# Key terms of the next cross attention computed in the last head of the current one

## Chip, cores and metric

One core of a Trainium2 chip. The metric is the device time in microseconds of one launch; lower is better. Before the change three runs gave 4591.18 to 4597.89 us, median 4594.65.

## The reference

Four transformer layers run one after the other over `x`, with a second input `ctx_1024` (the context) that is constant:

```python
x = _L0_xattn_ref(x, ctx_1024, ...)               # windowed self attention, feed-forward
x = _L1_xattn_ref(x, ctx_1024, ...)               # cross attention, gelu feed-forward
x = _L2_xattn_ref(x, ctx_1024, ctx_1024, ...)     # cross attention, layer norm
x = _L3_xattn_ref(x, ctx_1024, mask_1x1xSxS_bk0, ...)  # masked self, cross attention, feed-forward

# each cross attention, 16 heads of 8 dimensions, 1024 queries, 6404 keys:
q = (x @ Wq + bq).reshape(b, t, 16, 8)
k = (inp @ Wk + bk).reshape(b, s, 16, 8)
v = (inp @ Wv + bv).reshape(b, s, 16, 8)
attn = softmax(einsum('bthd,bshd->bhts', q, k) / sqrt(8))
out = einsum('bhts,bshd->bthd', attn, v) @ Wo + bo
```

The keys and values of all three cross attentions depend on `ctx_1024` and weights alone, the queries on the running `x`.

## The kernel before, in words

The program is a chain of phases. Each phase opens a block in which the engines run side by side with semaphores between them; at its end all engines meet, and POOL clears the phase's semaphores. A cross attention (`attend` in `program`) has four phases.

`query_terms` projects the queries and splits each fp32 value into three bf16 terms (high, middle, low), which SP stores to `q_parts` in device memory.

`key_terms` (L1191 on) does the same for the keys. It goes over 13 chunks of 512 context columns (the last has 260). TensorE multiplies in fp32 (L1217), ScalarE writes the high term (L1232, or L1234 with a bias), VectorE the rest (L1252, L1254), ScalarE the middle term (L1224), VectorE the low term (L1243); SP stores the three terms to `k_parts` (L1274), with three buffers in turn. SP's queue begins with twelve loads of the query terms from `q_parts` into `qb` (L1266), 8 rows each. POOL meanwhile fills rows 32 to 63 and 96 to 127 of the key ring with ones (L1209); row 48 and its twin must stay ones.

`cross_attention` (L1331 on) has a ring of three heads' keys (`KRING`) in `kb`. SP loads a head's keys with six transfers (L1372; 24, 16 and 8 rows for either half of the queries), two heads ahead, then the negated maxima of a head as an extra row of the queries (L1380), and stores a head's sums to `o_whole` (L1385). Head 0 first gets its row maxima alone: TensorE writes scores into `mxb` (L1420), VectorE reduces them (L1537), 52 units a head, with the value projections of the context between them (L1430). After that the program is a list of `NOPS` = 1077 operations, in turn of two score tiles and of one. For each, TensorE computes scores in `sc` (L1446, three banks), ScalarE takes exponentials (L1518), and TensorE adds the products with the values to `acc` (L1473), in step with the maxima of the following head. A score operation waits for the exponential two operations ahead:

```python
def score_op(n):
    if n >= 2:
        pe.wait_ge(exp_ready, n - 1)
```

In the last head, number 15, there is no following head, so no unit of maxima is left. `take_values` (L1548) copies a head's sums once all its value products are done. The phase ends when both `o_stored` semaphores say that the stores have landed.

`cross_output` then reads the sums back and divides. Between the second and the third cross attention stands the masked self attention, which uses the first 3,072 columns of the key ring (`clear_self_rows`, `self_attention`).

## Time and profile before

| what | value |
|---|---|
| median of 3 runs | 4594.65 us |
| the profiled execution's own time | 4605.47 us |
| its span on the core | 4603.5 us |
| TensorE matmul busy | 3836.9 us (83%) |
| VectorE busy | 3455.6 us (75%) |
| ScalarE busy | 2867.1 us (62%) |
| GpSimd busy | 258.4 us (6%) |
| mean granted TensorE clock | 0.878 |

The profile is of one execution. PE is TensorE, PEld its weight loads, DVE VectorE, ACT ScalarE, POOL GpSimd, SPq the issues of SP's DMA queue. A busy share is an average over stages with different limits. "idle before <-" names what an engine waited for. Granted clock 1.00 is 2.4 GHz and 0.50 is 1.2 GHz.

### The profile page before, as it was taken

The numbers are of one execution on the slowest core, as the hardware profiler recorded it, in microseconds if no ns is written. First come the engines' busy times: TensorE is split into PE (matmuls) and PEld (weight loads), VectorE is DVE, ScalarE is ACT, GpSimd is POOL, SyncE is SP. The second block draws the span as 40 slices with busy tenths as digits, with TensorE's granted clock in tenths as the row PEclk, the third lists the DMA queues.
The fourth block names the chain that finished last, engine by engine and source line by source line (L and its number), as shares of the span: only waits on it lengthen the run. The fifth ranks groups of instructions, "written<-read, shape, count | busy, mean of one in ns | idle before, by whom it ended". The sixth has DMA issues, their size and how long they took to land. (4 is left out here: it accounts for less than half of the span.)

```text
span 4603.5 us, 83947 instructions
## 1 busy us (share of the span) xinstructions
PE 3836.9 (83%) x34296; PEld 1292.0 (28%) x34358; DVE 3455.6 (75%) x3306; ACT 2867.1 (62%) x4073; POOL 258.4 (6%) x183
## 2 busy tenths in 40 slices
PE   6897489999999965899999999389838999999996
PEld 2564122222222212222222222145412222222221
DVE  4332389989989715989999895489839999998981
ACT  0332147778877841678778788245424777877884
POOL 3000100000000010000000000234310000000000
PEclk9556679999999985899999999699957999999998
DMA  2000401111111013111111100200040111011100
GB/s 87 1 0 0 85 12 25 25 25 18 20 25 25 4 32 69 24 25 17 22 25 25 23 15 4 52 13 5 3 85 12 25 25 25 15 24 25 25 4 20
DMA packets 54250, 113.98 MB, mean 25 GB/s; under 512 B 9424, under 2 KB 44368, under 8 KB 48912
## 3 DMA queue, kind: packets, MB, share of 16 engines
q1 hardware_dynamic: 53904, 109.09, 13.4%
q8 instruction: 251, 4.11, 0.4%
q14 instruction: 95, 0.78, 0.1%
HBM read 83.46 MB, written 25.50 MB: 24 GB/s over the span
## 5 line engine op out<-in xcount | busy, mean ns | idle before, releaser
L1537 DVE TENSOR_REDUCE chunk_max<-max_scores 128x2 f32<-128x1024 f32 (+1 forms) x2496 | 2801.3, 1179 | 325.4 <-PE max_scores L1420 304.6
L1518 ACT ACTIVATE probs<-scores 128x512 f32<-128x512 f32 (+1 forms) x3231 | 2475.9, 809 | 664.0 <-PE scores L1446 634.3
L1473 PE MATMUL values_sum<-probs,values 128*9 128x256 f32 x19584 | 1402.7, 392 | 1.7 <-ACT probs L1518 1.7
L1446 PE MATMUL scores<-queries,key_ring 49*128 49x512 bf16 x4800 | 1251.4, 392 | 80.7 <-ACT probs L1518 48.9
L1420 PE MATMUL max_scores<-key_ring,queries 48*128 48x512 bf16 (+1 forms) x4992 | 949.7, 396 | 246.5 <-DVE chunk_max L1537 195.0
L1473 PEld LDWEIGHTS values_sum<-probs,values 128*9 128x9 f32 x19584 | 383.8, 90 | 852.9 <-issue 575.3
L1446 PEld LDWEIGHTS scores<-queries,key_ring 49*128 49x128 bf16 x4800 | 309.8, 94 | 912.3 <-ACT probs L1518 762.3
L1420 PEld LDWEIGHTS max_scores<-key_ring,queries 48*128 48x128 bf16 x4992 | 245.6, 95 | 681.9 <-DVE chunk_max L1537 618.8
L1059 ACT ACTIVATE probs<-scores 128x512 f32<-128x512 f32 x256 | 138.4, 592 | 106.1 <-PE scores L1011 106.1
L1085 DVE TENSOR_REDUCE chunk_max<-max_scores 128x1024 f32 (+1 forms) x128 | 154.9, 1213 | 21.4 <-PE max_scores L967 21.3
L1548 DVE COPY values_sum_s<-values_sum 128x256 f32<-128x256 f32 x48 | 20.0, 416 | 187.7 <-PE values_sum L1473 187.7
L1499 ACT ACTIVATE values<-scores 128x512 f32<-128x512 f32 (+2 forms) x45 | 25.1, 564 | 209.7 <-PE scores L1430 196.6
L1217 PE MATMUL k_product<-context,squares 128*128 128x512 f32 (+1 forms) x78 | 59.7, 907 | 108.4 <-DVE k_rest L1254 56.4
L1076 POOL TENSOR_TENSOR probs_low<-probs 128x512 bf16<-128x512 f32 (+1 forms) x128 | 135.6, 1060 | 189.0 <-ACT probs L1059 189.0
L1108 DVE TENSOR_TENSOR probs_low<-probs 128x512 bf16<-128x512 f32 x128 | 142.3, 1113 | 1.2 <-ACT probs L1059 1.2
L1209 POOL MEMSET key_ring<- 32x9606 f32 x6 | 48.6, 8098 | 1567.3 <-POOLq L120 1567.1
L611 ACT ACTIVATE pt_tokens_s<-pt_tokens 128x512 f32<-128x512 f32 x32 | 19.1, 597 | 182.6 <-PE pt_extra L533 182.6
L967 PE MATMUL max_scores<-mask_query_key,ident_b 128*128 128x512 bf16 x256 | 97.8, 382 | 31.2 <-DMA key_ring<-k_self 30.6
L1430 PE MATMUL scores<-squares,context 128*128 128x128 f32 x288 | 70.0, 426 | 43.0 <-DVE values_sum L1550 43.0
L575 DVE RECIPROCAL inverse<-total 128x8 f32<-128x8 f32 x16 | 3.2, 203 | 129.6 <-ACT probs L603 129.6
L1011 PE MATMUL scores<-mask_key_query,ident_b 128*128 128x512 bf16 x256 | 96.8, 378 | 4.4 <-ACT queries L1047 0.9
L965 PE MATMUL max_scores<-key_ring,queries 128*128 (+1 forms) x242 | 92.6, 382 | 1.7 <-DVE chunk_max L1085 1.3
(179 smaller groups left out, 2054.3 us busy)
## 6 DMA issues: line engine op xcount, KB each, us to landing
key_ring<-k_parts SPq DMA_DIRECT2D x96, 300.2 KB
key_ring<-k_parts SPq DMA_DIRECT2D x96, 200.1 KB
k_parts<-k_part SPq DMA_DIRECT2D x108, 128.0 KB, 2.3
key_ring<-k_parts SPq DMA_DIRECT2D x96, 100.1 KB
o_whole<-values_sum_s SPq DMA_DIRECT2D x48, 128.0 KB, 9.2
queries<-q_parts SPq DMA_DIRECT2D x36, 128.0 KB
context<-in_ctx_t SPq DMA_DIRECT2D x1, 3202.0 KB, 17.0
q_parts<-q_part SPq DMA_DIRECT2D x12, 256.0 KB, 2.8
```

The costliest lines, as they stand in the source:

```text
L965: mm = pe.matmul(out, qb[:, bass.ds(qof + t * P, P)], kb[:, bass.ds(kof, cw)], start=True, stop=False)
L967: mm = pe.matmul(out, k.ident_b[:], mask[0][:, bass.ds(i * cw + t * nk, cw)], start=False, stop=True)
L1011: mm = pe.matmul(sc_bank[c][0:tk, :], k.ident_b[:], mask[1][:, bass.ds((i * TPI + j) * N + c * HALF, HALF)], start=False, stop=True)
L1059: act.activation(pr[0:tk, 2 * j + c, :], sc_bank[c][0:tk, :], ACT.Exp).then_inc(exp_ready, 1)
L1076: pool.tensor_tensor(pr_low[0:tk, 2 * j, 0:mine], pr[0:tk, 2 * j, 0:mine], high(2 * j, 0, mine), ALU.subtract).then_inc(low_pool, 1)
L1085: dve.tensor_reduce(mx[:, bass.ds(slot * (ni * QT) + i * QT + 2 * u, 2)], mx_bank[u % 2][:, :, 0:cw], AX.X, ALU.max).then_inc(max_taken, 1)
L1108: dve.tensor_tensor(pr_low[0:tk, half, 0:HALF], pr[0:tk, half, 0:HALF], high(half, 0, HALF), ALU.subtract).then_inc(low_dve, 1)
L1420: mm = pe.matmul(mxb[:, w % 2, half, 0:width], qb[rows, HALF * h + P * j:HALF * h + P * (j + 1)], keys(rows, h, CHUNK * c, CHUNK * c + wid ...
L1446: return pe.matmul(sc[:, g % 3, :], keys(rows, h, P * t, P * (t + 1)), qb[rows, q], start=True, stop=True)
L1473: mm = pe.matmul(acc[32 * b:32 * b + WV, 0:QBLOCK], vb[rows, h, t, :], pr[rows, slot, QBLOCK * (b % 2):QBLOCK * (b % 2 + 1)], start=(t == ...
L1518: act.activation(pr[:, a % RING:a % RING + b - a, :], sc[:, a % 3:a % 3 + b - a, :], ACT.Exp)\
L1537: dve.tensor_reduce(mx[:, h % 2, c, :, j], mxb[:, w % 2, :, 0:width], AX.X, ALU.max)\
```

## The change

`key_terms` runs for the first cross attention only. For the second and third, the same terms are computed in the last head of the cross attention before: TensorE gets one fp32 matmul after every fourth operation from number `NOPS - 62` on (`next_keys`), in the banks `mxb` that the maxima have left; VectorE does all four splitting operations (`next_key_parts`), with two buffers; SP stores them and then loads the keys of the next layer's first two heads, all ahead of the store of the last head's sums. The count of heads runs on over the three layers (`first + h`), so that the ring slots follow on; the `keys_loaded` semaphores are kept across phases. Each layer has its own `k_parts`. The query loads move from `key_terms` to the start of `cross_attention`, and TensorE waits for them behind three value projections. In the remaining `key_terms`, SP waits for the memsets before its first store and issues the first two heads' key loads at the end. The self attention uses ring slot 1, whose rows of ones are written again beside a layer norm.

```diff
-def key_terms(k, wk, bk, kb, qb, q_parts, k_parts):
+def load_head_keys(k, sp, k_parts, first, h):
+    for half in range(2):
+        for p, run_length in enumerate(K_RUNS):
+            row = 64 * half + FIRST_ROW[p]
+            sp.dma_start(keys_at(k, first + h, slice(row, row + HD * run_length)),
+                         k_parts[h, 0:run_length].rearrange("p d n -> (p d) n"))\
+              .then_inc(k.keys_loaded[(first + h) % KRING], 16)
+def key_terms(k, wk, bk, kb, k_parts):
...
         @block.sync
         def _(sp):
-            for half in range(2):
-                for p in range(NPART):
-                    for r in range(K_RUNS[p]):
-                        row = 64 * half + FIRST_ROW[p] + HD * r
-                        sp.dma_start(qb[row:row + HD, 0:H * HALF].rearrange("r (h n) -> r h n", h=H),
-                                     q_parts[:, p, :, HALF * half:HALF * (half + 1)].rearrange("h d n -> d h n"))\
-                          .then_inc(fetched, 16)
+            sp.wait_ge(ones, 2)
             for c in range(NCHUNK):
...
-            sp.wait_ge(fetched, 16 * 2 * NTERM)
+            load_head_keys(k, sp, k_parts, 0, 0)
+            load_head_keys(k, sp, k_parts, 0, 1)
...
-            load_keys(0)
-            load_keys(1)
+            for half in range(2):
+                for p in range(NPART):
+                    for r in range(K_RUNS[p]):
+                        row = 64 * half + FIRST_ROW[p] + HD * r
+                        sp.dma_start(qb[row:row + HD, 0:H * HALF].rearrange("r (h n) -> r h n", h=H),
+                                     q_parts[:, p, :, HALF * half:HALF * (half + 1)].rearrange("h d n -> d h n"))\
+                          .then_inc(fetched, 16)
             max_rows(0)
...
+            if following is not None:
+                next_parts = following[2]
+                for c in range(NCHUNK):
+                    sp.wait_ge(k_low, c + 1)
+                    for p in range(NPART):
+                        sp.dma_start(next_parts[:, p, :, CHUNK * c:CHUNK * c + width(c)], k_part[:, p, c % 2, 0:width(c)])\
+                          .then_inc(k_stored[c % 2], 16)
+                for b in range(2):
+                    sp.wait_ge(k_stored[b], 16 * NPART * len(range(b, NCHUNK, 2)))
+                load_head_keys(k, sp, next_parts, first + H, 0)
+                load_head_keys(k, sp, next_parts, first + H, 1)
             store_values(H - 1)
...
+            def next_keys(c):
+                if c == 0:
+                    pe.wait_ge(max_taken, NENTRY)
+                if c >= 2:
+                    pe.wait_ge(k_rest, c - 1)
+                pe.matmul(mxb[:, c % 2, 0, 0:width(c)], following[0], k.ctx_t[:, CHUNK * c:CHUNK * c + width(c)],
+                          start=True, stop=True).then_inc(k_product, 1)
...
             for c in range(3):
                 value_projection(c)
+            pe.wait_ge(fetched, 16 * 2 * NTERM)
...
+                if following is not None and (n - LAST_HEAD_OP) % 4 == 0 and 0 <= n - LAST_HEAD_OP < 4 * NCHUNK:
+                    next_keys((n - LAST_HEAD_OP) // 4)
...
+            def next_key_parts(c):
+                bias, b, n = following[1], c % 2, width(c)
+                src, high, middle, low = mxb[:, b, 0, 0:n], *(k_part[:, p, b, 0:n] for p in range(NPART))
+                left = k_left[:, b, 0:n]
+                dve.wait_ge(k_product, c + 1)
+                if c >= 2:
+                    dve.wait_ge(k_stored[b], 16 * NPART * (c // 2))
+                if bias is None:
+                    dve.tensor_copy(high, src).then_inc(k_high, 1)
+                    dve.wait_ge(k_high, c + 1)
+                    dve.tensor_tensor(left, src, high, ALU.subtract).then_inc(k_rest, 1)
...
+                dve.tensor_copy(middle, left).then_inc(k_mid, 1)
+                dve.wait_ge(k_mid, c + 1)
+                dve.tensor_tensor(low, left, middle, ALU.subtract).then_inc(k_low, 1)
...
+                if h == H - 1 and following is not None:
+                    for c in range(NCHUNK):
+                        next_key_parts(c)
                 take_values(h)
...
+                if a == 0:
+                    key_terms(k, k.w[prefix + wk], bk, kb, k_parts[0])
...
+                       beside=lambda pool: pool.memset(kb[32:64, SELF_SLOT * M:(SELF_SLOT + 1) * M].bitcast(F32), PAIR_OF_ONES))
```

Two places in the issued order. The first is TensorE in the steady part of layer 1's last head. `L1446` is a score matmul (`L1476` after), `L1473` a value product (`L1503` after). Before:

```order
L1446 MATMUL scores<-queries,key_ring 128x512 [waits exp_ready_184]
L1446 MATMUL scores<-queries,key_ring 128x512
L1446 MATMUL scores<-queries,key_ring 128x512 [waits exp_ready_184]
L1473 MATMUL values_sum<-probs,values 9x256 [waits exp_ready_184]
L1473 MATMUL values_sum<-probs,values 9x256 x3
L1473 MATMUL values_sum<-probs,values 9x256 [waits exp_ready_184]
L1473 MATMUL values_sum<-probs,values 9x256 x3
L1446 MATMUL scores<-queries,key_ring 128x512 [waits exp_ready_184]
```

Now, the same place:

```order
L1476 MATMUL scores<-queries,key_ring 128x512 [waits exp_ready_193]
L1476 MATMUL scores<-queries,key_ring 128x512
L1476 MATMUL scores<-queries,key_ring 128x512 [waits exp_ready_193]
L1503 MATMUL values_sum<-probs,values 9x256 [waits exp_ready_193]
L1503 MATMUL values_sum<-probs,values 9x256 x3
L1503 MATMUL values_sum<-probs,values 9x256 [waits exp_ready_193]
L1503 MATMUL values_sum<-probs,values 9x256 x3
L1513 MATMUL max_scores<-context,squares 128x512 [waits k_rest_183]
L1476 MATMUL scores<-queries,key_ring 128x512 [waits exp_ready_193]
```

Behind the two value tiles, and ahead of the next pair of scores, a key matmul (`L1513`) now stands. It waits for VectorE's rest of two chunks earlier.

The second is SP's queue at the end of layer 1's cross attention, from the store of head 13's sums on. Before:

```order
L1385 DMA o_whole<-values_sum_s 128x256 [waits acc_taken_187]
L1380 DMA queries<-neg_max_rows 1x4x128 [waits max_taken_180]
L1380 DMA queries<-neg_max_rows 1x4x128
L1385 DMA o_whole<-values_sum_s 128x256 [waits acc_taken_187] x2
L1335 UNCONDITIONAL_BRANCH [waits o_stored_189,o_stored_188]
```

Now, from the second load of head 15's maxima on (of the 39 stores of key terms the first and the last chunk's are shown, of the twelve key loads the first three; the last is the store of sums that was the second of the pair before):

```order
L1395 DMA queries<-neg_max_rows 1x4x128
L1400 DMA o_whole<-values_sum_s 128x256 [waits acc_taken_196]
L1424 DMA k_parts<-k_part 16x8x512 [waits k_low_185]
L1424 DMA k_parts<-k_part 16x8x512 x2
L1424 DMA k_parts<-k_part 16x8x260 [waits k_low_185]
L1424 DMA k_parts<-k_part 16x8x260 x2
L1205 DMA key_ring<-k_parts 24x6404 [waits k_stored_187,k_stored_186]
L1205 DMA key_ring<-k_parts 16x6404
L1205 DMA key_ring<-k_parts 8x6404
L1400 DMA o_whole<-values_sum_s 128x256 [waits acc_taken_196]
L1351 UNCONDITIONAL_BRANCH [waits o_stored_198,o_stored_197]
```

The store of the last sums has moved behind 39 stores and 12 loads, and the phase's end waits for it as before.

## Rows read from the trace of the kernel before

**Rows 1.** Page, costliest groups: busy us, mean ns, idle us before it, its releaser
```profile
L1537 DVE TENSOR_REDUCE chunk_max<-max_scores 128x2 f32<-128x1024 f32 (+1 forms) x2496 | 2801.3, 1179 | 325.4 <-PE max_scores L1420 304.6
```

**Rows 2.** Timeline of layer 1's key phase: start us, us, engine, line, operation, idle before
```profile
477.90 8.24 SPq L1266 DMA_DIRECT2D queries<-q_parts  x12
477.90 16.25 POOL L1209 MEMSET key_ring<- 32x9606 f32 x2 [350.47 <-POOLq L120]
...
505.38 0.69 ACT L1234 ACTIVATE k_part<-k_product,vectors 128x512 bf16<-128x512 f32 x1 [21.24 <-DMA k_parts<-k_part]
...
539.19 4.44 SPq L1372 DMA_DIRECT2D key_ring<-k_parts  x12
...
553.62 1.04 PE L1420 MATMUL max_scores<-key_ring,queries 48*128 48x512 bf16 x4 [8.96 <-DMA key_ring<-k_parts]
```

**Rows 3.** Timeline of layer 2's key phase and the start of its cross attention
```profile
1711.19 9.29 SPq L1266 DMA_DIRECT2D queries<-q_parts  x12
...
1773.07 6.00 SPq L1372 DMA_DIRECT2D key_ring<-k_parts  x12
...
1787.26 1.03 PE L1420 MATMUL max_scores<-key_ring,queries 48*128 48x512 bf16 x4 [7.97 <-DMA key_ring<-k_parts]
```

**Rows 4.** Timeline of layer 3's key phase and the start of its cross attention
```profile
3357.31 9.01 SPq L1266 DMA_DIRECT2D queries<-q_parts  x12
...
3420.04 4.39 SPq L1372 DMA_DIRECT2D key_ring<-k_parts  x12
...
3436.16 1.03 PE L1420 MATMUL max_scores<-key_ring,queries 48*128 48x512 bf16 x4 [10.65 <-DMA key_ring<-k_parts]
```

**Rows 5.** Stretch of layer 2's key phase: busy us (count) by engine, clock, DMA share, GB/s
```profile
1719.00:1721.00 2.00, 0.00 (x0) 0.00 (x0) 0.00 (x0) 0.00 (x0) 1.95 (x2) 1.00 0.57 58
```

**Rows 6.** Page, DMA issues: count, KB each, median us from issue to landing
```profile
k_parts<-k_part SPq DMA_DIRECT2D x108, 128.0 KB, 2.3
...
queries<-q_parts SPq DMA_DIRECT2D x36, 128.0 KB
```

**Rows 7.** Stretch early in layer 2's cross attention, columns as in rows 5
```profile
1795.00:1797.00 2.00, 1.48 (x6) 0.56 (x5) 2.00 (x3) 0.00 (x0) 0.00 (x0) 0.50 0.25 43
```

**Rows 8.** SP's timeline at a head's end in layer 1; landings of all transfers with `o_whole`
```profile
1470.16 2.15 SPq L1372 DMA_DIRECT2D key_ring<-k_parts  x6
1474.61 0.35 SPq L1385 DMA_DIRECT2D o_whole<-values_sum_s  x1
...
DMA to landing us min/median/max: 1.7/8.9/10.8
```

**Rows 9.** Timeline of layer 1's last head, TensorE, then ScalarE
```profile
1643.01 1.05 PE L1473 MATMUL values_sum<-probs,values 128*9 128x256 f32 x16
1643.99 0.60 PE L1446 MATMUL scores<-queries,key_ring 49*128 49x512 bf16 x3
...
1645.50 0.88 PE L1446 MATMUL scores<-queries,key_ring 49*128 49x512 bf16 x3 [0.36 <-ACT probs L1518]
...
1644.42 3.02 ACT L1518 ACTIVATE probs<-scores 128x1024 f32<-128x1024 f32 x4 [0.28 <-PE scores L1446]
```

**Rows 10.** Timeline of the end of layer 1's last head
```profile
1660.24 0.42 DVE L1548 COPY values_sum_s<-values_sum 128x256 f32<-128x256 f32 x1 [56.54 <-PE values_sum L1473]
1660.69 0.33 SPq L1385 DMA_DIRECT2D o_whole<-values_sum_s  x1
```

**Rows 11.** Timeline of layer 1's feed-forward phase: fp32 matmuls of 512 columns back to back
```profile
1693.39 7.10 PE L149 MATMUL product<-hidden,w 128*128 128x512 f32 x16 [1.03 <-PEq L135]
```

**Rows 12.** Groups of instructions: the dearest of VectorE's key-term operations
```profile
L1254 DVE SCALAR_TENSOR_TENSOR k_rest<-k_product,vectors,k_part 128x512 f32<-128x512 f32 (+1 forms) x26 | 19.0, 730 | 85.0 <-ACT k_part L1234 85.0
```

**Rows 13.** Stretches: inside layer 1's last head, and near a head's end, columns as in rows 5
```profile
1616.00:1624.00 8.00, 6.98 (x79) 2.10 (x77) 0.00 (x0) 7.44 (x11) 0.00 (x0) 1.00 0.00 0
1476.00:1478.00 2.00, 2.00 (x19) 0.44 (x16) 1.98 (x2) 1.06 (x2) 0.00 (x0) 0.50 0.51 81
```

More of the change, by code:

```diff
@@ L48 @@
 TURN_AFTER = 2
+LAST_HEAD_OP = NOPS - 62
 NENTRY = H * (HEAD_UNITS + 1)
 QBLOCK = 256
+SELF_SLOT = (2 * H + 2) % KRING
 LAG = 2
@@ L1182, in score_rows, with width, keys_at, keys_count @@
     return slice(64 * half, 64 * half + KROWS + 1)
-def key_terms(k, wk, bk, kb, qb, q_parts, k_parts):
+def width(c):
+    return min(CHUNK, M - CHUNK * c)
+def keys_at(k, g, rows, lo=0, hi=M):
+    at = (g % KRING) * M
+    return k.key_ring[rows, at + lo:at + hi]
+def keys_count(g):
+    return 16 * 2 * NPART * (g // KRING + 1)
+def load_head_keys(k, sp, k_parts, first, h):
[6 more added lines that the diff above has]
+def key_terms(k, wk, bk, kb, k_parts):
     nc = k.nc
@@ L1328, in tiles_through, with cross_attention @@
     return done
-def cross_attention(k, kb, qb, vb, k_parts, o_whole, wv):
+def cross_attention(k, first, qb, q_parts, vb, k_parts, o_whole, wv, following):
     nc = k.nc
@@ L1348, in cross_attention @@
         v_ones = sem("v_ones")
-        keys_loaded = [sem("keys_loaded") for _ in range(KRING)]
+        fetched = sem("fetched")
+        k_product = sem("k_product")
+        k_high = sem("k_high")
+        k_rest = sem("k_rest")
+        k_mid = sem("k_mid")
+        k_low = sem("k_low")
+        k_stored = [sem("k_stored") for _ in range(2)]
         max_scores = sem("max_scores")
@@ L1360, in cross_attention, with keys @@
         block = open_phase(k, ctx)
-        def keys(half, h, lo, hi):
-            at = (h % KRING) * M
-            return kb[half, at + lo:at + hi]
+        def keys(rows, h, lo, hi):
+            return keys_at(k, first + h, rows, lo, hi)
         @block.sync
         def _(sp):
-            def load_keys(h):
-                for half in range(2):
-                    for p, run_length in enumerate(K_RUNS):
-                        row = 64 * half + FIRST_ROW[p]
-                        sp.dma_start(keys(slice(row, row + HD * run_length), h, 0, M),
-                                     k_parts[h, 0:run_length].rearrange("p d n -> (p d) n"))\
-                          .then_inc(keys_loaded[h % KRING], 16)
             def max_rows(h):
@@ L1393, in _ @@
                         sp.wait_ge(scores_ready, op_of_slot(HEAD_SLOTS * h - 1) + 1)
-                    load_keys(h + 2)
+                    load_head_keys(k, sp, k_parts, first, h + 2)
                 if h >= 1:
@@ L1414, in max_step @@
                 c, j = u // 4, u % 4
-                width = min(CHUNK, M - CHUNK * c)
                 if u == 0:
-                    pe.wait_ge(keys_loaded[h % KRING], 16 * 2 * NPART * (h // KRING + 1))
+                    pe.wait_ge(k.keys_loaded[(first + h) % KRING], keys_count(first + h))
                 for half in range(2):
                     rows = head_rows(half)
-                    mm = pe.matmul(mxb[:, w % 2, half, 0:width], qb[rows, HALF * h + P * j:HALF * h + P * (j + 1)],
-                                   keys(rows, h, CHUNK * c, CHUNK * c + width), start=True, stop=True)
+                    mm = pe.matmul(mxb[:, w % 2, half, 0:width(c)], qb[rows, HALF * h + P * j:HALF * h + P * (j + 1)],
+                                   keys(rows, h, CHUNK * c, CHUNK * c + width(c)), start=True, stop=True)
                 mm.then_inc(max_scores, 1)
@@ L1548, in take_values @@
                 dve.tensor_copy(acc_s[:, h % 2, :], acc[:, 0:QBLOCK]).then_inc(acc_taken, 1)
+            def next_key_parts(c):
[9 more added lines that the diff above has]
+                    dve.tensor_tensor(left, src, high, ALU.subtract).then_inc(k_rest, 1)
+                else:
+                    dve.tensor_scalar(high, src, bias, None, ALU.add).then_inc(k_high, 1)
+                    dve.wait_ge(k_high, c + 1)
+                    dve.scalar_tensor_tensor(out=left, in0=src, scalar=bias, in1=high, op0=ALU.add, op1=ALU.subtract)\
+                       .then_inc(k_rest, 1)
+                dve.wait_ge(k_rest, c + 1)
+                dve.tensor_copy(middle, left).then_inc(k_mid, 1)
+                dve.wait_ge(k_mid, c + 1)
+                dve.tensor_tensor(low, left, middle, ALU.subtract).then_inc(k_low, 1)
             dve.memset(acc[:], 0.0).then_inc(acc_zeroed, 1)
@@ L1630, in program @@
         q_parts = nc.dram_tensor("q_parts", [H, NPART, HD, N], BF16).ap()
-        k_parts = nc.dram_tensor("k_parts", [H, NPART, HD, M], BF16).ap()
+        k_parts = [nc.dram_tensor(f"k_parts_{a}", [H, NPART, HD, M], BF16).ap() for a in range(3)]
         k_self = nc.dram_tensor("k_self", [H, NPART, HD, N], BF16).ap()
```

37 lines of the change are left out of this document (21 added, 16 removed).

## Prediction

> **What bounds the kernel now.** I read the page's table of costliest groups first: VectorE's maxima (2,496 reductions, 2,801 us) fill most of the three cross attentions, and VectorE idles ahead of them only 325 us in all [rows 1]. The change leaves those steady heads alone, so the price is at their edges. I read three more views there.
>
> The timeline around the first layer's key phase: from its start at 477.90 to the start of its cross attention at 539.19 is 61.3 us, and the first maximum matmul starts at 553.62, 14.4 us later [rows 2]. For the second layer it is 1711.19, 1773.07, 1787.26: 61.9 and 14.2 us [rows 3]. For the third 3357.31, 3420.04, 3436.16: 62.7 and 16.1 us [rows 4]. TensorE, VectorE and ScalarE mostly sleep in these stretches. In the first, ScalarE's fourth chunk waits 21.24 us, to 505.38, for a store of key terms [rows 2]; the stores stand behind twelve query loads.
>
> The stretches view: while only query loads run, the transfer engines are 0.57 busy and move 58 GB/s [rows 5]. The keys of two heads, issued at 1773.07, are still landing in the slice 1795 to 1797 at a share of 0.25 [rows 3, 7], so they take about 23 us.
>
> The last head's timeline: ScalarE runs four exponentials in 3.02 us and waits 0.28 us for TensorE, and TensorE waits 0.36 us for ScalarE [rows 9]. VectorE has nothing to do for 56.54 us [rows 10].
>
> **The change, part by part.** T is the start of a cross attention.
>
> 1. *Two key phases go* (layers 2 and 3). Start to start they hold 61.9 and 62.7 us, phase borders included: **-124.6 us**.
>
> 2. *The query loads lose their cover in layers 2 and 3.* They are now issued at T, and TensorE waits for all twelve ahead of its first maximum. They are 12 x 128 KB [rows 6], 1.573 MB, at 58 GB/s [rows 5]: 27.1 us. From the other side, the first key-term store, issued behind them, freed ScalarE 27.5 us after the phase's start [rows 2]. I take 27.5 us; bounds 24.5 (if the three chunks of stores in that stretch took 3 us of it) and 29. The first maximum comes at T+27.5 in place of T+14.2 and T+16.1: **+24.7 us** (18.7 to 27.7). What hid them was the key phase; only three value projections now lie beside them, which also lay inside the 14.2 us before; those of later chunks are written behind the wait.
>
> 3. *Layer 1 keeps its key phase, reordered.* The first store now waits for both memsets, done after 16.25 us [rows 2], and not for query loads. Three issues of some 0.6 us (twelve took between 4.44 and 9.29 us [rows 2, 3]) and a landing of 2.3 us [rows 6] free ScalarE at about 20.3 instead of 27.5, and the later chunks wait for no queue: -8 us (-7 to -9). The phase then issues the twelve key loads itself, 4.44 us in the row [rows 2], 6.00 for the next layer [rows 3]: +5. Then the cross attention starts with those loads some 6 us old, and the query loads behind them on the same SP queue. Does a later transfer wait for an earlier one? A store of sums issued 4.5 us behind a head's key loads lands after 8.9 us at the median, after 1.7 with nothing ahead [rows 8]: yes. So keys done at T-6+23 = T+17, then the queries, some 25 us more without their start-up: T+42, in place of T+14.4, +27.6. If the two ran side by side it would be T+27.5 (+13.1); at worst T+46 (+31.6). Layer 1 in all: **+24.6 us** (8.5 to 30.6).
>
>  The rows leave open whether keys and queries use the same transfer engines; the share of 0.57 says only that the queries use about nine of sixteen. The Trainium skill's page DMA: Bandwidth & Descriptors, section Why a DMA increments its semaphore by 16 and not by 1, speaks against this change: a copy uses the largest number of engines up to 16 that divides its slowest dimension, and always the lowest-numbered ones. By it the 8-row query loads and the 8-row key loads share eight engines, and the sum is as above; were the queries on engines that the keys leave early, layer 1 would cost about 11 us less.
>
> 4. *Thirteen fp32 matmuls in the last head of layers 1 and 2.* Each is two records on TensorE; sixteen such records take 7.10 us in the feed-forward phase [rows 11], so 0.87 to 0.89 us a chunk, 12.5 chunks' worth. Can the head hide it? One round is 3.02 + 0.28 = 3.30 us, and the rows make it one closed ring: scores end, ScalarE's two exponentials (3.02/2 = 1.51 us), TensorE's scores and two value tiles (scores at 1645.50 wait 0.36 us for ScalarE, tiles at 1643.01 to 1643.99), scores again, ScalarE waits 0.28 [rows 9]. By the order, the new matmul stands between the two tiles and the scores for which ScalarE is already waiting. There it delays ScalarE by its whole length: 12.5 x 0.87 = 10.9 us a head, **+21.8 us** (5.8 if both gaps swallow 0.64 of each; 28.8 if each opens another gap of 0.28).
>
>  VectorE's four operations a chunk cost at most 0.73 us each [rows 12], under 3 us beside a round of 4.15; they lie in its 56.54 idle us [rows 10] and cost nothing. SP's 39 stores lie there too. Were that cover gone, TensorE would wait on `k_rest`.
>
> 5. *What is queued ahead of the last sums.* SP issues the next layer's key loads before `store_values(H - 1)`. The last key matmul goes in ahead of the scores that started at 1647.29 [rows 9]; VectorE's four short operations, three issues and a landing put the first key load 5.6 us behind it, and all have landed 23 us later, 28.6 us behind it. The sums are copied at 1660.24 and their store is issued at 1660.69 [rows 10], at +13.4, and would land at +15.1. In the same queue it lands with the keys: +13.5 us a head, **+27 us** for two, since the phase waits for that store. Bounds 0 (no queueing) and 32.
>
> 6. *Costs nothing:* the removed memsets (POOL has no other work there), the memset of one ring slot beside a layer norm (8.1 us for 9,606 words, so 2.7 for 3,202, under the norm's work on other engines), and the self attention's move to another slot.
>
> Sum: -124.6 + 24.7 + 24.6 + 21.8 + 27.0 = **-26.5 us**. The profiled execution took 4605.5 us, so 4579 on its own account; it stood 10.8 us over the median of 4594.65. From the median: **4568 us**, -0.6%. All lower ends together give -91.6 (4503), all upper ends -5.7 (4589).
>
> **The rivals.**
>
> *No queueing*: the late sums and layer 1's queries are not held up by the keys. Then 27.0 and 14.5 us fall away: -68, **4527 us**. For it: the query loads keep only 0.57 of the engines busy. Against it: 8.9 against 1.7 us [rows 8].
>
> *The matmuls ride in the gaps*: 5.8 us in place of 21.8: **4552 us**. For it: TensorE waits 0.36 us a round. Against it: where the matmul stands.
>
> *Slower: TensorE falls to 1.2 GHz in the two last heads.* Granted clock was 0.50, the lower level, at 1476 to 1478, near a head's end [rows 13]. Of a round's 3.30 us the ring leaves 1.79 to TensorE (less the 1.51 of two exponentials), and 0.87 comes on top; at half speed each round costs 2.66 us more. All 26 rounds: +69, **4637 us**. It turns the gain into a loss from some five rounds a head (26.5 / 2 / 2.66). Against it: the clock stood at 1.00 through the last head [rows 13], and the matmul makes TensorE denser.
>
> *The change does not do what it says*: the order lists no second and third key phase and 13 added matmuls each in two last heads; I give it nothing.
>
> **How the numbers follow.** Likeliest case 0.56; no queueing 0.18; gaps 0.12; slower clock 0.07; no measurable change, by upper ends that add up, 0.07. The prediction is the first case's 4568. A measurement of this kernel can tell about 0.2% (9 us) from no change. The range, 4515 to 4592, takes in the first three cases and the upper ends and leaves out the slow clock. Faster by over 0.2%: 0.84; within: 0.09; slower: 0.07.
>
> **What would show each step.** From the q-term phase to the first maximum matmul: about 27.5 us in layers 2 and 3, some 42 in layer 1, with a wait for queries. Fourth chunk of layer 1's key phase 20 us after its start. Last head of layers 1 and 2: ScalarE groups 4.15 us apart instead of 3.30, clock 1.00. The last store of sums landing some 15 us after its issue. A landing near 2 us, a first maximum at T+28 in layer 1, rounds of 3.4 us, or a clock of 0.50 would each break its step.

## The result, and the profile after

The changed kernel takes **4579.16 us** at the median of six runs (4566.56 to 4583.78); the kernel before, in six runs beside it, 4596.27. The ratio is 0.9956, with a 95% interval of 0.994 to 0.9973: 0.4% less time, 12 to 28 us. The forecast was 26.5 us less, 4568 us, with a range from 4515 to 4592. The profiled executions have spans of 4603.5 and 4576.9 us, 26.6 apart.

That last number matches the forecast by luck: the medians differ by 17 us. The table cuts both profiled spans at the same events; "again" is a second profile of the unchanged kernel of the change, taken with the experiments (span 4573.1). The values are differences of start times in the timelines.

| stretch, us | before | after | again |
|---|---|---|---|
| start to the first key phase | 477.9 | 475.8 | 475.8 |
| key phase of layer 1 to its first maximum matmul | 75.7 | 104.5 | 105.3 |
| first maximum to the copy of head 14's sums, layer 1 | 1049.7 | 1048.2 | 1040.3 |
| from there to the copy of head 15's sums (the last head) | 57.0 | 70.6 | 70.7 |
| from there to the first read of the sums | 6.1 | 22.1 | 19.2 |
| output and feed-forward, to layer 2's first query-term store | 38.6 | 40.1 | 41.7 |
| from there to layer 2's first maximum | 82.3 | 30.9 | 31.7 |
| first maximum to the copy of head 14's sums, layer 2 | 1048.2 | 1044.2 | 1045.0 |
| last head of layer 2 | 57.0 | 70.6 | 70.6 |
| from there to the first read of the sums | 4.1 | 19.5 | 17.7 |
| to layer 3's first query-term store, with the self attention | 454.6 | 456.2 | 457.6 |
| from there to layer 3's first maximum | 85.1 | 30.9 | 32.0 |
| layer 3's heads and the end | 1167.4 | 1163.0 | 1165.5 |

The edges that the change touches add up to -18.1 us, near the medians' 17: 28.8 in layer 1's start, 27.3 in the two last heads, 31.4 behind them, and -51.4 and -54.2 at the starts of layers 2 and 3. The other 8.5 of the profiled pair's 26.6 lie almost whole in the steady heads, which the change leaves alone. Over the eleven profiled executions of this case that stretch of one layer took between 1040.3 and 1050.4 us, with no order by kernel.

**Layer 1's start.** The timeline of the changed kernel; columns as in [rows 2]:

```profile
475.80 16.25 POOL L1230 MEMSET key_ring<- 32x9606 f32 x2 [350.17 <-POOLq L122]
...
495.70 0.69 ACT L1255 ACTIVATE k_part<-k_product,vectors 128x512 bf16<-128x512 f32 x1 [13.62 <-DMA k_parts<-k_part]
...
528.29 4.44 SPq L1205 DMA_DIRECT2D key_ring<-k_parts  x12
...
534.20 27.95 SPq L1406 DMA_DIRECT2D queries<-q_parts  x12
...
580.32 1.03 PE L1450 MATMUL max_scores<-key_ring,queries 48*128 48x512 bf16 x4 [40.86 <-DMA queries<-q_parts]
```

Against [rows 2]: ScalarE's fourth chunk is free 19.9 us after the phase's start instead of 27.5, and the phase takes 58.4 us (475.80 to 534.20) instead of 61.3. But the first maximum comes 46.1 us behind the cross attention's start instead of 14.4, and the row names the queries' transfers as what ended the wait. The stretches view of the same time shows the transfers (busy us and count of PE, PEld, DVE, ACT, POOL, then the granted clock, the DMA share and GB/s):

```profile
540.00:550.00 10.00, 0.00 (x0) 0.00 (x0) 0.00 (x0) 0.12 (x1) 0.00 (x0) 0.58 0.68 96
550.00:560.00 10.00, 0.00 (x0) 0.00 (x0) 0.00 (x0) 0.00 (x0) 0.00 (x0) 0.50 0.52 64
560.00:570.00 10.00, 0.00 (x0) 0.00 (x0) 0.00 (x0) 0.00 (x0) 0.00 (x0) 0.50 0.56 63
```

First mostly keys, at the higher rate, then queries alone at little over half of the engines, as in [rows 5]. By the landings in the trace the last key arrives at 555.30 and the last query at 580.27.

**Starts of layers 2 and 3**, timeline:

```profile
1767.65 8.61 SPq L1406 DMA_DIRECT2D queries<-q_parts  x12
...
1792.38 1.04 PE L1450 MATMUL max_scores<-key_ring,queries 48*128 48x512 bf16 x4 [18.51 <-DMA queries<-q_parts]
...
3389.24 7.95 SPq L1406 DMA_DIRECT2D queries<-q_parts  x12
...
3413.93 1.03 PE L1450 MATMUL max_scores<-key_ring,queries 48*128 48x512 bf16 x4 [18.53 <-DMA queries<-q_parts]
```

No key phase stands ahead of either, and TensorE waits 18.5 us for the queries: T+24.7 in both, where [rows 3, 4] had T+14.2 and T+16.1.

**The last head**, timeline of TensorE, ScalarE, and then of TensorE's weight loads ("issue": the engine waited for nothing that the profile shows):

```profile
1645.40 1.05 PE L1503 MATMUL values_sum<-probs,values 128*9 128x256 f32 x16
1646.38 1.13 PE L1513 MATMUL max_scores<-context,squares 128*128 128x512 f32 x2
1647.44 0.60 PE L1476 MATMUL scores<-queries,key_ring 49*128 49x512 bf16 x3
...
1648.95 0.88 PE L1476 MATMUL scores<-queries,key_ring 49*128 49x512 bf16 x3 [0.36 <-ACT probs L1559]
...
1643.52 3.02 ACT L1559 ACTIVATE probs<-scores 128x1024 f32<-128x1024 f32 x4 [1.34 <-PE scores L1476]
1647.88 3.02 ACT L1559 ACTIVATE probs<-scores 128x1024 f32<-128x1024 f32 x4 [1.33 <-PE scores L1476]
```

```profile
1646.38 0.30 PEld L1513 LDWEIGHTS max_scores<-context,squares 128*128 128x128 f32 x2 [0.43 <-issue]
```

A round is 4.36 us (1643.52 to 1647.88) in place of 3.30 in [rows 9], 1.06 more. ScalarE's wait grew from 0.28 to 1.33, by the whole of it, while TensorE still waits 0.36: the ring is closed, and nothing was swallowed. The new matmul holds TensorE from 1646.38 to the next scores at 1647.44, 1.06 us. Its weight load starts only with it and 0.43 us behind the loads of the value tiles. The granted clock stays at 1.00 through both last heads, as a stretch inside layer 1's shows (the value before the last two, DMA share and GB/s):

```profile
1654.00:1658.00 4.00, 3.64 (x32) 0.96 (x31) 2.18 (x4) 2.67 (x4) 0.00 (x0) 1.00 0.36 98
```

VectorE's four operations a chunk take 0.69 + 0.69 + 0.43 + 0.69 us inside each round and are waited for by nobody but SP.

**Behind the last head.** SP's timeline, with VectorE's copy of the sums, and the landings of all stores of sums:

```profile
1699.16 0.42 DVE L1588 COPY values_sum_s<-values_sum 128x256 f32<-128x256 f32 x1 [11.15 <-PE values_sum L1503]
...
1691.34 4.71 SPq L1205 DMA_DIRECT2D key_ring<-k_parts  x12
1699.62 0.35 SPq L1400 DMA_DIRECT2D o_whole<-values_sum_s  x1
1719.53 0.83 SPq L357 DMA_DIRECT2D w<-in_ff_w  x2
```

```profile
DMA to landing us min/median/max: 1.7/9.3/17.3
```

The store goes out 8.3 us behind the first key load and lands after up to 17.3 us, where the longest landing of the same program line was 10.8 before [rows 8]. Meanwhile no engine works, and the transfers run at 104 GB/s:

```profile
1702.00:1710.00 8.00, 0.00 (x0) 0.00 (x0) 0.00 (x0) 0.00 (x0) 0.00 (x0) 0.51 0.80 104
```

### The profile page after: what moved, and what is told of

The parts are those of the page before. It is cut to its first block and busy times, and to the rows that moved or that the text cites. A ratio compares the mean times of both kernels' runs of the same rounds, so it can differ in the third digit from the quotient of the medians.

```text
span 4576.9 us, 83846 instructions
## 1 busy us (share of the span) xinstructions
PE 3812.0 (83%) x34296; PEld 1281.6 (28%) x34358; DVE 3486.2 (76%) x3358; ACT 2837.7 (62%) x4021; POOL 228.7 (5%) x180
## 5 line engine op out<-in xcount | busy, mean ns | idle before, releaser
L1503 PE MATMUL values_sum<-probs,values 128*9 128x256 f32 x19584 | 1398.3, 391 | 1.7 <-ACT probs L1559 1.7
L1476 PE MATMUL scores<-queries,key_ring 49*128 49x512 bf16 x4800 | 1248.2, 391 | 81.2 <-ACT probs L1559 49.6
L1503 PEld LDWEIGHTS values_sum<-probs,values 128*9 128x9 f32 x19584 | 383.5, 90 | 853.0 <-issue 577.8
L1476 PEld LDWEIGHTS scores<-queries,key_ring 49*128 49x128 bf16 x4800 | 307.6, 94 | 915.0 <-ACT probs L1559 751.8
L613 ACT ACTIVATE pt_tokens_s<-pt_tokens 128x512 f32<-128x512 f32 x32 | 19.1, 597 | 182.6 <-PE pt_extra L535 182.6
L151 PE MATMUL product<-normed,squares 128*128 128x512 f32 x16 | 14.9, 1087 | 89.2 <-PEq L122 89.2
L545 PE MATMUL o<-pt_tokens_s,v_tokens 128*64 128x128 f32 x256 | 62.9, 426 | 20.8 <-ACT pt_extra_s L614 20.8
```

The source lines that it names most:

```text
L1476: return pe.matmul(sc[:, g % 3, :], keys(rows, h, P * t, P * (t + 1)), qb[rows, q], start=True, stop=True)
L1503: mm = pe.matmul(acc[32 * b:32 * b + WV, 0:QBLOCK], vb[rows, h, t, :], pr[rows, slot, QBLOCK * (b % 2):QBLOCK * (b % 2 + 1)], start=(t == ...
```

## The experiments

The account to be tested: keys and queries share transfer engines, and what is queued behind the keys waits for them; the shape of the query loads, not their bytes, makes them slow; the added matmul costs its full length in the ring. The rival at each step is another cause, which would leave the time where it is when the suspect is moved. Each kernel is the changed one with the edit named; line numbers shift by a few. "Before" is always the kernel before on the same chip.

### The same kernel again

No edit.

> The changed kernel once more, on the chip and beside the runs of these three, to see how far its own stretches vary. By its six runs: 0.9956 of the kernel before, 0.994 to 0.997. Its stretch from layer 1's key phase to the first maximum came out at 104.5 us, and at 96.4 and 103.2 in two variants that issue the same instructions there; if that is chance in how the transfers interleave, it lands between 95 and 106 again.

Measured: 4576.19 us (ten runs, 4566.35 to 4585.5), ratio 0.9959 (0.9945 to 0.9972). The result holds. Layer 1's start took 105.3 us once more, the first copy-to-read 19.2.

### Layer 1 with its order of before

The query loads go back to the start of `key_terms`, the key loads to the start of the first `cross_attention`; layers 2 and 3 stay as changed.

```diff
-def key_terms(k, wk, bk, kb, k_parts):
+def key_terms(k, wk, bk, kb, qb, q_parts, k_parts):
...
-            sp.wait_ge(ones, 2)
+            for half in range(2):
+                for p in range(NPART):
+                    for r in range(K_RUNS[p]):
...
-            load_head_keys(k, sp, k_parts, 0, 0)
-            load_head_keys(k, sp, k_parts, 0, 1)
+            sp.wait_ge(fetched, 16 * 2 * NTERM)
...
+            else:
+                load_head_keys(k, sp, k_parts, 0, 0)
+                load_head_keys(k, sp, k_parts, 0, 1)
```

> Layer 1 alone is put back to the order of before: its key phase begins with the twelve query loads, and the first two heads' keys are loaded at the start of its cross attention. Layers 2 and 3 keep the change. In the changed kernel's profile layer 1's key phase took 58.4 us and its first maximum matmul came 46.1 us behind the start of the cross attention, against 61.3 and 14.4 us before. Theory (queries queue behind the keys): the 28.8 us come back, so about 4550 us against 4579 for the changed kernel, with a first maximum at T+14. Rival (layer 1 lost the time in its heads, by clock or contention, and the wait only moved it): the first maximum at T+14, but the time stays within 10 us of 4579.

Measured: 4559.3 us (five runs), ratio 0.9917 (0.9902 to 0.9932), against 0.9956: some 18 us less. Its timeline at layer 1:

```profile
539.56 4.41 SPq L1205 DMA_DIRECT2D key_ring<-k_parts  x12
...
555.51 1.04 PE L1460 MATMUL max_scores<-key_ring,queries 48*128 48x512 bf16 x4 [9.74 <-DMA key_ring<-k_parts]
```

The first maximum is back at T+16, and the wait is again one for keys. The stretch took 78.7 us instead of 104.5, 25.8 less. So layer 1's reordering alone costs about what the whole change gives, and its price is the wait for queries that lost their cover and stand behind the keys. The median came out 9 us over the expectation. The profile finds time lost outside the edit: 4 us in the steady heads of the three layers together, and 5 us at the starts of layers 2 and 3, whose query loads landed later than in the changed kernel's profile (34.3 and 32.3 us from the query-term store to the first maximum, against 30.9 twice).

### Query loads on ScalarE's queue (layer 1)

```diff
+            if not first:
+                for half in range(2):
+                    for p in range(NPART):
+                        for r in range(K_RUNS[p]):
+                            row = 64 * half + FIRST_ROW[p] + HD * r
+                            act.dma_start(qb[row:row + HD, 0:H * HALF].rearrange("r (h n) -> r h n", h=H),
...
```

(SP issues its twelve only `if first`.)

> In layer 1's cross attention the twelve query loads are issued on ScalarE's queue in place of SP's; layers 2 and 3 issue them on SP as in the changed kernel. The key loads of two heads stand ahead of them on SP's queue. Theory A (the order within SP's queue makes the queries late): the first maximum at T+27 to T+30. Theory B (keys and queries are carried by the same transfer engines, whichever queue issues them): both share the engines, and the first maximum stays at T+40 to T+46. ScalarE's copies of the first value projections start some 5 to 10 us later in either case and cost nothing, since TensorE waits for the queries.

Measured: 4579.53 us (one run).

```profile
529.28 4.44 SPq L1205 DMA_DIRECT2D key_ring<-k_parts  x12
535.22 24.58 ACTq L1545 DMA_DIRECT2D queries<-q_parts  x12
...
573.61 1.04 PE L1451 MATMUL max_scores<-key_ring,queries 48*128 48x512 bf16 x4 [33.11 <-DMA queries<-q_parts]
```

T+38.4, where a free path would give T+24.7, as in layers 2 and 3. The changed kernel had T+46.1, but that landing wanders by itself: in the executions of this case whose twelve loads stand on SP's queue as changed it came at T+46.1, 47.0, 45.0, 43.9 and once, in the kernel with the sums ahead of the keys below, at T+38.2. So the second queue bought nothing that can be told from no gain, and certainly not the 21 us that separate queues would be worth if the queue were the limit. By itself T+38.4 lies between the two expected ranges, nearer to that of shared engines; the execution with T+38.2 on the one queue makes it tell. The issues agree: nothing else stood in ScalarE's queue, and the twelve took 24.58 us to issue, where they took 8.24 with nothing ahead [rows 2]. What the two transfers share lies behind the queues. In the stretches view the share is the one that queries have alone (0.52 and 0.56 above), only the rate differs:

```profile
550.00:560.00 10.00, 0.00 (x0) 0.00 (x0) 0.00 (x0) 0.16 (x1) 0.00 (x0) 0.50 0.53 87
```

The execution with T+38.2 shows 76 and 87 GB/s in its two stretches from 550 to 570, at shares of 0.49 and 0.56. Why equal shares move 61 to 87 GB/s from one execution to the next stays open.

### Query terms stored as 48 rows, fetched by two loads

```diff
+                for r in range(K_RUNS[p]):
+                    row = FIRST_ROW[p] + HD * r
+                    sp.dma_start(q_rows[row:row + HD].rearrange("d h n -> h d n"), part[p][:]).then_inc(stored[p], 16)
...
-                for p in range(NPART):
-                    for r in range(K_RUNS[p]):
-                        row = 64 * half + FIRST_ROW[p] + HD * r
-                        sp.dma_start(qb[row:row + HD, 0:H * HALF].rearrange("r (h n) -> r h n", h=H),
-                                     q_parts[:, p, :, HALF * half:HALF * (half + 1)].rearrange("h d n -> d h n"))\
-                          .then_inc(fetched, 16)
+                sp.dma_start(qb[64 * half:64 * half + KROWS, 0:H * HALF].rearrange("r (h n) -> r h n", h=H),
+                             q_parts[:, :, HALF * half:HALF * (half + 1)]).then_inc(fetched, 16)
```

The same bytes arrive in `qb`. The store side writes the high term three times, the middle one twice: six stores for three.

> The query terms are stored in the order in which the cross attention wants them (48 rows, terms repeated, six stores of 256 KB in place of three), and fetched with two loads of 48 rows in place of twelve of 8 rows; the bytes fetched are the same. In the changed kernel the first maximum comes at T+24.7 in layers 2 and 3, where the fetch ran alone, at T+46.1 in layer 1. Theory (a load of 8 rows keeps only about half of the transfer engines busy, so 1.57 MB take 24 us at some 60 GB/s): T+12 to T+15 in layers 2 and 3, a DMA share near 1.0 in the fetch, 10 to 12 us less in each; layer 1 gains as much or more, the three extra stores cost 1 to 2 us a layer, so 25 to 35 us less in all than the changed kernel. Rival (packets of 1 KB, not the number of engines, limit the fetch, or device memory does): the share stays near 0.57 and nothing is won.

Measured: 4551.25 us (six runs), ratio 0.99 (0.9881 to 0.9918), 25 us under the changed kernel on the same chip. Layer 2's start in its timeline:

```profile
1742.72 3.79 SPq L715 DMA_DIRECT2D q_rows<-q_part  x6
...
1751.09 1.29 SPq L1408 DMA_DIRECT2D queries<-q_rows  x2
...
1765.97 1.03 PE L1451 MATMUL max_scores<-key_ring,queries 48*128 48x512 bf16 x4 [8.84 <-DMA queries<-q_rows]
```

T+14.9 instead of T+24.7, 14.2 before the change; the stores' issue took 3.79 us for six. Two stretches, first this kernel's while only queries load, then the changed kernel's:

```profile
1757.00:1763.00 6.00, 0.13 (x2) 0.00 (x0) 0.00 (x0) 0.63 (x1) 0.00 (x0) 0.77 1.09 134
```

```profile
1776.00:1784.00 8.00, 0.00 (x0) 0.00 (x0) 0.00 (x0) 0.00 (x0) 0.00 (x0) 0.58 0.56 68
```

The same 1.573 MB, at twice the share and twice the rate. The rival here was the packets of 1 KB. They are of 1 KB in both stretches, and rate over share is the same, 121 and 123 GB/s, so a packet takes as long as before and twice as many are under way. The slowness of the loads was their shape. In layer 1 the first maximum moved from T+46.1 to T+27.1 (563.35 against a start at 536.24): the queries still stand behind the keys, but take less. In the table's stretches the starts of the three cross attentions save 19.1, 7.7 and 8.7 us, 35.5 together; the median shows 25, and this profile's steady heads took 10 us more than the changed kernel's.

### Key loads behind the store of the last sums

```diff
+            store_values(H - 1)
+            if following is not None:
                 load_head_keys(k, sp, next_parts, first + H, 0)
                 load_head_keys(k, sp, next_parts, first + H, 1)
-            store_values(H - 1)
```

> In the last heads of layers 1 and 2 SP stores the last sums first and issues the next layer's twelve key loads after that. Nothing else differs from the changed kernel. There the next phase began 19.9 us (layer 1) and 19.1 us (layer 2) behind the issue of the last sums' store, against 3.9 and 3.6 us before. Theory (one queue, landings in order of issue): the sums land about 2 us after their issue; SP's issues of twelve key loads (some 5 us) lie at the phase's end; and the reads of the sums in the next phase now queue behind the keys for up to 20 us, so the total stays within 8 us of the changed kernel's, and the wait shows on the first reciprocal in place of the phase's end. Rival (the keys slow only what is in the air beside them, no order): reads of the sums land after 5 to 8 us and about 20 to 30 us are won in all.

Measured: 4599.05 us (one run), with 4598.52 for before. SP's timeline at the end of layer 1, then VectorE's first operation of the next phase:

```profile
1695.93 0.34 SPq L1400 DMA_DIRECT2D o_whole<-values_sum_s  x1
1696.32 4.46 SPq L1205 DMA_DIRECT2D key_ring<-k_parts  x12
...
1705.23 0.58 SPq L1641 DMA_DIRECT2D totals<-o_whole  x1
...
1727.64 6.59 DVE L1649 RECIPROCAL totals<-totals 128x256 f32<-128x256 f32 x4 [31.80 <-DMA sums<-o_whole]
```

From the copy to the first read 9.8 and 8.0 us instead of 22.1 and 19.5; the longest landing of the store is 10.7 us. That confirms the mechanism. But now the reads stand behind the keys: they are issued at 1705.23 and VectorE has them only at 1727.64, and the stretch behind the reads grew from 40.1 to 59.3 and from 66.6 to 82.4 us. The wait moved on by one step of the queue. The total was expected within 8 us of the changed kernel's, and this one run is 20 us over it. The two edges behind the heads cost 11 us more than they gave, where the theory had them about even; the rest is mostly 11 us in the steady heads, less 8 us in layer 1's start, neither of which the edit touches.

### Key loads behind the reads of the sums

The two lines leave the end of `cross_attention` for SP's part of `cross_output`, behind its eight reads of the sums.

```diff
-                load_head_keys(k, sp, next_parts, first + H, 0)
-                load_head_keys(k, sp, next_parts, first + H, 1)
...
+            if following is not None:
+                load_head_keys(k, sp, following[2], first + H, 0)
+                load_head_keys(k, sp, following[2], first + H, 1)
```

> The next layer's twelve key loads leave the last head and are issued in the output phase, behind the eight reads of the sums; nothing else differs from the changed kernel. From the copy of the last sums to the first of those reads it took 22.1 us (layer 1) and 19.5 us (layer 2) in the changed kernel, 6.1 and 4.1 before; with the loads issued ahead of the reads the wait only moved, to 59.3 us in place of 40.1 between the reads and the next query terms. Theory (what is issued first lands first, and only what is issued behind the keys waits): 6 and 4 us again, the stretch after the reads within 3 us of before in layer 1, where nothing needs the queue; in layer 2 the two mask loads queue behind the keys and may cost up to 10 us. In all 20 to 31 us less than the changed kernel, 4548 to 4559 us. Rival (key loads slow whatever runs beside them): the reads themselves get slower and less than 10 us is won.

Measured: 4547.55 us (five runs), ratio 0.989 (0.9871 to 0.991), 29 us under the changed kernel. SP and VectorE in its timeline:

```profile
1696.26 0.34 SPq L1400 DMA_DIRECT2D o_whole<-values_sum_s  x1
...
1702.31 0.58 SPq L1638 DMA_DIRECT2D totals<-o_whole  x1
...
1705.63 6.59 DVE L1649 RECIPROCAL totals<-totals 128x256 f32<-128x256 f32 x4 [9.46 <-DMA sums<-o_whole]
...
1707.42 4.65 SPq L1205 DMA_DIRECT2D key_ring<-k_parts  x12
```

Copy to read is 6.6 and 4.5 us. In layer 1 nothing is late behind it (38.8 us to the next query terms, 38.6 before). In layer 2 that stretch took 73.2 us instead of 66.6: the loads of the self attention's masks now stand behind the keys.

### The key matmul behind one value tile

```diff
-LAST_HEAD_OP = NOPS - 62
+LAST_HEAD_OP = NOPS - 60
```

> The thirteen key matmuls of a last head go in two operations later (number NOPS - 60 on), so behind a single value tile, where TensorE waited 0.36 us for ScalarE. In the changed kernel a round took 4.36 us against 3.30 before, and the head 13.6 us longer. Theory (the ring of scores, exponentials, value tiles is closed, and only the wait at that place can swallow part of the matmul): a round of 3.9 to 4.0 us, some 4.5 to 5.5 us less a head and 9 to 11 us less in all than the changed kernel. Rival (TensorE's whole work, or contention with VectorE and the stores, sets the round): 4.3 us or more at either place and no gain.

This puts the same 13 matmuls two operations later, into the other half of the four-operation round. TensorE, then ScalarE in its timeline:

```profile
1644.00 0.62 PE L1503 MATMUL values_sum<-probs,values 128*9 128x256 f32 x8
1644.55 1.12 PE L1513 MATMUL max_scores<-context,squares 128*128 128x512 f32 x2
1645.60 0.60 PE L1476 MATMUL scores<-queries,key_ring 49*128 49x512 bf16 x3
...
1642.11 3.03 ACT L1559 ACTIVATE probs<-scores 128x1024 f32<-128x1024 f32 x4 [0.90 <-PE scores L1476]
...
1646.04 3.03 ACT L1559 ACTIVATE probs<-scores 128x1024 f32<-128x1024 f32 x4 [0.89 <-PE scores L1476]
```

A round is 3.93 us instead of 4.36, and both last heads took 65.1 us instead of 70.6. The matmul still holds TensorE for 1.05 us (1644.55 to 1645.60), but the wait of 0.36 us for ScalarE that stood here is gone, and it costs 0.63 us a round instead of 1.06. So its place decides how much of it is paid. The time was 4577.19 us (five runs), ratio 0.9946 (0.9933 to 0.996). That overlaps the changed kernel's interval: the 11 us are plain in the trace and not resolved by the medians.

### All together, and the masks ahead

The next kernel joins the four edits: layer 1's order of before, query terms as 48 rows, keys behind the reads, the matmul behind one tile.

> Four edits together on the changed kernel: layer 1 in the order of before, the key matmuls two operations later, the key loads behind the reads of the sums, the query rows in two loads of 48 rows. Theory (the costs are at different places and add up): 24 us of layer 1's edge, 10 of the matmuls, 25 of the late sums, 22 of the query fetches in layers 2 and 3, so some 80 us less than the changed kernel: 4490 to 4510 us. Rival (the edges share one limit, as the transfer engines, so that a gain at one is given back at the next): over 4530 us.

Measured: 4498.4 us (five runs), ratio 0.9793 (0.9771 to 0.9814). The starts of the three cross attentions took 65.1, 22.9 and 22.3 us, the last heads 65.1, copy to read 6.6 and 4.5. In layer 2 the stretch behind the reads is 76.4 us. Beside the masks' wait for the keys it shows this, from the timeline of VectorE and GpSimd: a multiplication that takes 0.69 us otherwise takes 5.33 us while GpSimd converts a mask.

```profile
2874.83 0.69 DVE L307 TENSOR_TENSOR t<-t,t 128x512 f32<-128x512 f32 x1
...
2878.82 5.33 DVE L307 TENSOR_TENSOR t<-t,t 128x512 f32<-128x512 f32 x1
...
2876.59 7.02 POOL L1756 TENSOR_SCALAR mask_query_key<-mask_bytes_query_key 128x8192 bf16<-128x8192 uint8 x1 [1161.77 <-DMA mask_bytes_query_key<-in_mask_qk]
```

The last kernel also loads the masks ahead of the reads:

```diff
-        attend(1, k.x, None, None)
+        attend(1, k.x, None, None, then=load_masks)
```

`load_masks` runs between `cross_attention` and `cross_output`.

> The four edits of e8 and one more: in layer 2 the two mask loads are issued ahead of the reads of the sums and of the key loads, where before they stood behind both. In e8 the stretch from the first read of the sums to the next query terms took 76.4 us in layer 2, against 65.7 before, with POOL waiting for the first mask until 37 us behind the first read. Theory (again only the order in the queue): the masks land within 10 us, the reads of the sums come 5 to 8 us later than in e8 since 2 MB stand ahead of them, and the stretch falls to 66 to 70 us, so 4 to 10 us less in all: 4488 to 4494 us. Rival (the keys slow the layer norm or the masks' work whatever the order): 75 us or more again.

Measured: **4491.51 us** (five runs, 4488.9 to 4496.78), ratio 0.9771 (0.9757 to 0.9786), the fastest version. Layer 2's stretch behind the reads is 66.9 us, as in the changed kernel (66.6), and the multiplication takes 0.69 us again.

## Why the prediction was right, point by point

The direction, the range and each mechanism held; the sizes held less well. Three costs were larger than priced, by 4.2, 5.5 and 4.4 us, and that of the later layers' query loads 5.6 us smaller, so the edges gave 18.1 us instead of 26.5 and the medians 17. That one error lay the other way was luck.

1. *Two key phases go, -124.6*: right. The stretches that held them shrank by 51.4 and 54.2 us; with 10.5 and 8.6 back from step 2 that is 124.7.
2. *Query loads uncovered, +24.7*: the term was too large, **+19.1**. T+24.7 was near the lower bound of 24.5; the 27.5 came from a row with stores behind the loads, and 27.1 from a rate of 58 GB/s, where the loads alone now run at 68. (In other executions these landings came up to 3.4 us later.) That the shape is what makes them slow, the 48-row kernel shows: T+14.9.
3. *Layer 1, +24.6*: **+28.8**. The phase itself came out as said, 58.4 against 58.3 us, ScalarE free after 19.9 against 20.3. The queries landed at T+46.1 instead of T+42. The term that was too small is the keys': the last one landed at T+21.1 (555.30), 27.0 us behind their first issue, where the prediction had T+17 and 23; the queries then took 25.0 us more, as it said. The 23 us were read from the slices in which transfers still start; in the kernel before, too, the last landing of [rows 3]'s twelve loads came at 1798.39, 25.3 us behind the first issue. In the other executions of the same instructions the queries landed at T+38.2 to T+47.0, with the keys at T+20.2 to T+21.1 in all, so the spread is the queries'. The kernel with layer 1's old order shows that the cost is this one.
 That keys and queries share engines is what the two-queue kernel says. The Trainium skill (DMA: Bandwidth & Descriptors, Why a DMA increments its semaphore by 16 and not by 1) has it that a copy uses the largest number of engines up to 16 that divides the slowest dimension of both its sides, the lowest-numbered ones. By that rule 8 rows go over eight engines and 48 over sixteen, the 48-row loads take half as long, and keys and 8-row queries meet on the same eight; key loads of 24 rows go over twelve. The trace agrees: shares of 0.56 and 1.09, rates of 68 and 134 GB/s, and no free path on the second queue. It also has eight landings for each 8-row query load, sixteen for each 48-row one, and 72 for the six key loads of a head, which is twice 12, 16 and 8.
4. *Thirteen matmuls a head, +21.8*: **+27.3**. The mechanism was right to the engine: the ring is closed, the gap of 0.36 us stayed, and ScalarE waits for the whole. The size was wrong because 0.87 us was read from matmuls back to back [rows 11]. Between value tiles and scores the matmul occupies 1.06 us. Its weight load starts only with it, which fits the difference; no run separates the two. Moved behind one tile, it costs 0.63.
5. *Last sums behind the keys, +27*: **+31.4**. The store landed 17.3 us after its issue at the most instead of 15, since the last key landed at 1716.74, 25.4 us behind the first issue, and not after 23. Both experiments with the order of the queue remove the wait, and the first shows that what comes next in the queue inherits it.
6. *Others, 0*: held. VectorE's operations lie in its idle time; the stretches behind the reads grew by 1.5 and 0.9 us, and the short ones that the change does not touch moved by 2 us at most.

The rivals: no queueing would have shown a landing near 2 us; it was 17.3. Matmuls in the gaps would have shown rounds of 3.4 us; they were 4.36. The slower clock did not come: 1.00 in the last heads, the higher of its two levels. Two slips in the prediction's sums bear on nothing: a round of 3.30 and 0.87 us is 4.17 us, not 4.15, and its upper ends add to -5.5, not -5.7. What the forecast did not have was how far the steady heads wander, up to 10 us a layer between executions. That is as much as a term, and why the pair of profiles (26.6) and the medians (17) differ. What makes them wander was not tried.

## What to carry to other kernels

Work moved into another phase to use idle engines takes its transfers along: list what stands behind them in each queue. Here 125 us were taken out, 107 came back at four edges, and four edits in which loads are reordered and widened and the matmul is moved, with the masks' loads ahead, took 88 us off the changed kernel's median, with the idea kept. Before inserting an instruction into a ring of two engines, look for the place where the waiting engine is not already due, and price it from a row with the same neighbours, not from a stream of its own kind. And cut both traces at the same events: totals of two executions agreed here for a reason that was not the change.

## What the runs showed of the hardware

- Loads of 8 rows in packets of 1 KB kept 0.49 to 0.57 of the transfer engines busy at 58 to 87 GB/s; the same bytes in loads of 48 rows 1.09 at 134 GB/s.
- The same twelve loads behind the same keys landed between T+38.2 and T+47.0 in five executions, with the share at about 0.56 and the rate between 61 and 87 GB/s; the keys ahead of them varied by 1 us.
- One fp32 matmul of 512 columns: 0.87 us in a row of its kind, 1.06 between others.
- A VectorE multiplication with both inputs in SBUF, 0.69 us otherwise, took 5.33 us in the kernel with four edits beside GpSimd's 7.02 us conversion of the masks, and ended at 2884.15, 0.54 us behind GpSimd. In the changed kernel the same operation took 1.26 us (2955.39 to 2956.65) and also ended 0.5 us behind GpSimd's (2949.10 + 7.02 = 2956.12). In the kernel before it took 2.01 us and ended at 2926.33, GpSimd's at 2925.79. The subtraction that reads `mean` from a bank stayed at 0.69 us beside such a conversion (2888.12, beside 2886.04 to 2893.06). The Trainium skill (GPSIMD Engine Reference, 1. Specifications) says that GpSimd's way into SBUF is shared with VectorE and contended by VectorE instructions with two SBUF inputs; the trace agrees.
